# Token names as a 257th column of the expert rows, and score units of one batch with two head pairs in different row halves

### What is the reference?

```python
q = (xn @ Wq).reshape(b, n, HEADS, DIM_HEAD).transpose(0, 2, 1, 3) * scale
k, v = jnp.split(cn @ Wkv, 2, axis=-1)
sim = jnp.einsum('bhid,bjd->bhij', q, k) + mask[:, None, :, :]
attn = jax.nn.softmax(sim, axis=-1)
out = jnp.einsum('bhij,bjd->bhid', attn, v)
out = out.transpose(0, 2, 1, 3).reshape(b, n, INNER) @ Wout
```

```python
top_logits, top_idx = jax.lax.top_k(xt @ gate_w, k)
exp_mask = exp_mask * (exp_rank < cap).astype(jnp.int32)
exp_batches = jnp.einsum('nec,nd->ecd', sec_mask, xt)
h = jnp.einsum('ecd,edh->ech', exp_batches, c_fc) + fc_bias
h = jax.nn.gelu(h, approximate=False)
exp_out = jnp.einsum('ech,ehd->ecd', h, c_proj) + proj_bias
out = jnp.einsum('nec,ecd->nd', cb_weight, exp_out)
```

### What was edited?

Each normed token row gets the token's name as a 257th column (XN_ROWS), so that one scatter carries both. The name differs between a token's two choices, so the column is rewritten between the first 8 scatters and the second 8. The scatter of names, its wait and its load fall away. There are three `slots_in`, one for each expert layer, which GpSimd's queue fills with blanks and names during the first stage. The names of the first blocks are loaded by small DMAs (128 x 1), those of the other blocks are copied out of the fetched rows by DVE.

```diff
-    XN_ALL = sb("XN_all", [P, TILES, D])
+
+    XN_ROWS = sb("XN_rows", [P, TILES, D + 1])
+    XN_ALL, XN_NAMES = XN_ROWS[:, :, 0:D], XN_ROWS[:, :, D]
...
-    slots_in = nc.dram_tensor("slots_in", (SLOTS + 2 * TOKENS, D), F32).ap()
+    slots_in_of = [nc.dram_tensor(f"slots_in{n}", (SLOTS + 2 * TOKENS, D + 1), F32).ap() for n in range(3)]
     by_choice = nc.dram_tensor("by_choice", (2 * TOKENS + SLOTS + FREE_BLOCKS * P, D), F32).ap()
-    slot_names_of = [nc.dram_tensor(f"slot_names{n}", (SLOTS + 2 * TOKENS, 1), I32).ap() for n in range(3)]
-    CHOICE_NAMES, NO_NAMES, PAD_NAMES = sb("choice_names", [P, 2 * TILES], I32), sb("no_names", [P, 32], I32), sb("pad_names", [P, 32], I32)
+    CHOICE_NAMES, NO_NAMES, PAD_NAMES = sb("choice_names", [P, 2 * TILES]), sb("no_names", [P, 32]), sb("pad_names", [P, 32], I32)
```

```diff
+    def a2_pool(pool):
+
+        blank = W2Q[:].rearrange("p a b -> p (a b)").bitcast(F32)[:, 0:BLANK_ROWS * (D + 1)].rearrange("p (a d) -> p a d", d=D + 1)
+        for n in range(CLEARINGS):
+            first = BLANK_ROWS * n
+            rows = min(BLANK_ROWS, SLOTS // P - first)
+            if n:
+                pool.wait_ge(BLANKS_STORED, 48 * n)
+            nc.gpsimd.tensor_copy(blank[:, 0:rows, D], NO_NAMES[:, first:first + rows]).then_inc(S("blank named"), 1)
+            pool.wait_ge(S("blank named"), n + 1)
+            for slots_in in slots_in_of:
+                nc.gpsimd.dma_start(slots_in[0:SLOTS, :].rearrange("(p a) d -> p a d", p=P)[:, first:first + rows, :],
+                                    blank[:, 0:rows, :]).then_inc(BLANKS_STORED, 16)
 
```

```diff
+        by_products = 1 if capacity else 2
...
-            sp.dma_start(B2[n % 2], rows[0:1, BOTH + HB:EXPERT_ROW].rearrange("o (q p) -> p (o q)", p=P),
-                         allow_slow_non_contiguous=True).then_inc(S(f"w2 {n % 2}"), 16)
+            sp.dma_start(B2[n % 3], rows[:, BOTH + HB:EXPERT_ROW]).then_inc(S(f"w2 {n % 2}"), 16)
...
-                fetch_rows(sp, 1)
-                fetch_rows(sp, 2)
+                for n in range(by_products, 3):
+                    fetch_rows(sp, n)
+                for n in range(by_products):
+                    for u, (at, m) in enumerate(parts):
+                        sp.dma_start(NAMES_FIRST[0:m, n, u:u + 1], slots_in[n * size + at:n * size + at + m, D:D + 1],
+                                     allow_slow_non_contiguous=True).then_inc(S("names of slots"), 16)
...
-                        sp.wait_ge(S("slots turned"), n + 2)
+                        sp.wait_ge(S("slots here"), DC * (n + 2))
...
-                        sp.wait_ge(S("yT"), DC * (n + 1))
+                        sp.wait_ge(S("down"), DC * (n + 1))
+                        if n:
+                            sp.wait_ge(S("y"), n * n_parts)
...
-                    if n == 1:
-                        sp.wait_ge(NAMED, 16 * 2 * TILES * (turn + 1))
-                        sp.wait_ge(S("no names"), 1)
-                        for u, (at, m) in enumerate(parts):
-                            sp.dma_start(NAMES_OF[0:m, u, :],
-                                         slot_names[0:blocks * size, :].rearrange("(b s) o -> s (b o)", s=size)[at:at + m, :],
-                                         allow_slow_non_contiguous=True).then_inc(S("names of slots"), 16)
...
+                    if n == TILES:
+                        pool.wait_ge(S("second names"), 1)
                     nc.gpsimd.indirect_dma_start(slots_in[:, :], bass.IndirectOffsetOnAxis(ap=SLOT_TO[:, n:n + 1], axis=0),
-                                                 XN_ALL[:, n % TILES, :], None).then_inc(SCATTERED, 16)
-                for n in (1, 2):
-                    pool.wait_ge(S(f"rows {n % 2}"), rows_loaded(n))
-                for n in range(2 * TILES):
-                    nc.gpsimd.indirect_dma_start(slot_names[:, :], bass.IndirectOffsetOnAxis(ap=SLOT_TO[:, n:n + 1], axis=0),
-                                                 CHOICE_NAMES[:, n:n + 1], None).then_inc(NAMED, 16)
-                pool.wait_ge(S("names of slots"), 16 * n_parts)
+                                                 XN_ROWS[:, n % TILES, :], None).then_inc(SCATTERED, 16)
                 for n in range(blocks):
...
+                    dve.wait_ge(SCATTERED, 16 * TILES * (2 * turn + 1))
+                    nc.vector.tensor_copy(XN_NAMES, CHOICE_NAMES[:, TILES:2 * TILES]).then_inc(S("second names"), 1)
...
+                def keep_names(n, names):
+                    for u, (at, m) in enumerate(parts):
+                        c.go(nc.vector.tensor_copy(NAMES_OF[0:m, u, n:n + 1], names(u, m)))
 
                 def keep_slots(n):
...
+                    if n >= by_products:
+                        keep_names(n, lambda u, m: ROWS[n % 2][0:m, u, D:D + 1])
...
+                    if n < by_products:
+                        dve.wait_ge(S("names of slots"), 16 * n_parts * by_products)
+                        keep_names(n, lambda u, m: NAMES_FIRST[0:m, n, u:u + 1])
+                        c.settle()
...
-                        nc.vector.tensor_copy(Y[n % 2][0:m, u, :], y_at(u, m)).then_inc(S("y"), 1)
+                        nc.vector.tensor_tensor(Y[n % 2][0:m, u, :], y_at(u, m), B2[n % 3][0:m, :], ALU.add).then_inc(S("y"), 1)
```

```diff
-            nc.vector.tensor_tensor(sm, SCORES[u % 2].rearrange("p (b k) -> p b k", k=KEYS), MASKS[t % 2], ALU.add)\
+            mask = MASKS[t % 2][:, u % PAIRS // 4, :].unsqueeze(1).broadcast_to([P, 2, KEYS])
+            nc.vector.tensor_tensor(sm, PS[:, 0:1024].rearrange("p (r k) -> p r k", r=2)[:, :, 0:KEYS], mask, ALU.add)\
                 .then_inc(S("l0x masked"), 1)
...
-            r, k = p // 4, p % 4
-            if u >= 2:
-                pe.wait_ge(S("l0x masked"), u - 1)
-            for b in range(2):
-                last = nc.tensor.matmul(SCORES[u % 2][:, b * KEYS:(b + 1) * KEYS],
+            b, k = p // 4, p % 4
+            if u:
+                pe.wait_ge(S("l0x masked"), u)
+            for r in range(2):
+                last = nc.tensor.matmul(SCORES[r][:, 0:KEYS],
                                         QTA[64 * r:64 * r + 64, 2 * t + b, 2 * k:2 * k + 2, :].rearrange("p h t -> p (h t)"),
                                         KTA[64 * r:64 * r + 64, t, b * KEYS:(b + 1) * KEYS], start=True, stop=True)
...
-            pe.wait_ge(S("l0x oT"), 2 * (2 * t + r + 1))
+            pe.wait_ge(S("l0x oT"), 4 * (t + 1))
...
-            if n == 0 and t:
-                project(t - 1, 0)
             if n == 2 and t:
                 turn_o(t - 1, 1)
             if n == 4 and t:
+                project(t - 1, 0)
+            if n == 5 and t:
                 project(t - 1, 1)
 
```

More of the change, by code:

```diff
@@ L29 @@
 SLOTS = FREE_BLOCKS * FREE_BLOCK
[L30 to L31 removed]
+BLANK_ROWS = 3
+CLEARINGS = -(-(SLOTS // P) // BLANK_ROWS)
+CLEARED, BLANKS = 16 * 4, 16 * 3 * CLEARINGS
 EPS = 1e-5
@@ L641, in _ @@
             c.go(nc.vector.memset(W1Q[:], 0.0))
+            c.go(nc.vector.memset(W2Q[:], 0.0))
             dve.wait_ge(S("loaded"), 32)
@@ L1202, in _ @@
             a2_load(sp)
+        @block.gpsimd
+        def _(pool):
+            a2_pool(pool)
         @block.vector
@@ L1393, in logits, with gather @@
                             lambda i: GATE_W[:, i * EXPERTS:(i + 1) * EXPERTS], DC).then_inc(S("logits"), 1)
-                def gather_first():
+                def gather(n):
+                    if n:
+                        pe.wait_ge(S("slots here"), DC * n)
                     for t in range(TILES):
-                        pe.wait_ge(S("ones at"), t + 1)
+                        pe.wait_ge(S("ones at"), TILES * n + t + 1)
                         for q in range(DC):
-                            last = nc.tensor.matmul(TURNS5[q][:, 0:size], XN_ALL[:, t, q * P:(q + 1) * P], ONES_AT[:, t, :],
+                            last = nc.tensor.matmul(TURNS5[q][:, 0:size], XN_ALL[:, t, q * P:(q + 1) * P], ONES_AT[n][:, t, :],
                                                     start=(t == 0), stop=(t == TILES - 1))
@@ L1425, in up @@
                         side.sizes_tensor(pe)
-                    if n + 1 < blocks:
+                    if n + 1 < by_products:
+                        gather(n + 1)
+                    elif n + 1 < blocks:
                         turn_slots(n + 1)
@@ L1459, in _ @@
                     .then_inc(S("counts"), 1)
-                gather_first()
+                gather(0)
                 up(0)
@@ L1484, in keep_down @@
                         act.wait_ge(S("down"), DC * n + q + 1)
-                        nc.scalar.activation(YT[n % 2][:, q, :], DOWNS[q][:, 0:size], ACT.Identity, bias=B2[n % 2][:, q:q + 1])\
-                            .then_inc(S("yT"), 1)
+                        nc.scalar.copy(YT[n % 2][:, q, :], DOWNS[q][:, 0:size]).then_inc(S("yT"), 1)
                 for t in range(TILES):
```

89 lines of the change are left out of this document (46 added, 43 removed).

### Where does the old version spend its time?

The page is one execution under the profiler, slowest core; times in us unless marked ns, Lnnn a source line. Parts: engine busy times, 40 slices in busy tenths (PEclk is TensorE's granted clock), DMA queues, the critical chain, the costliest instruction groups (busy, mean ns, idle before and its releaser), DMA issues. The chain is left out here.

```text
span 1999.1 us, 25712 instructions
## 1 busy us (share of the span) xinstructions
PE 1599.0 (80%) x9566; PEld 1138.5 (57%) x9566; DVE 832.1 (42%) x2456; ACT 645.9 (32%) x1447; POOL 323.4 (16%) x336
## 2 busy tenths in 40 slices
PE   5999999964999398613899979956699936985994
PEld 2566777643677154402477756656699813434883
DVE  4663566645211464795466652240011145333111
ACT  2222455510232143324355543412233312311221
POOL 0000000002421174200222100006111111003411
PEclk9999799985999698855899989978899967856997
DMA  6210000005463500000100000006877530003543
GB/s 237 78 57 11 12 12 12 1 0 217 102 222 132 152 2 1 1 1 0 43 22 23 12 1 0 1 22 166 198 252 251 184 116 16 1 9 130 135 164 108
DMA packets 71687, 155.16 MB, mean 78 GB/s; under 512 B 31473, under 2 KB 49900, under 8 KB 60940
## 3 DMA queue, kind: packets, MB, share of 16 engines
q1 hardware_dynamic: 63499, 135.66, 21.8%
q0 software_dynamic: 8064, 17.86, 2.4%
HBM read 129.18 MB, written 24.31 MB: 77 GB/s over the span
## 5 line engine op out<-in xcount | busy, mean ns | idle before, releaser
L348 PE MATMUL PS<-work 128*128 128x160 f32 (+3 forms) x2368 | 457.9, 352 | 30.7 <-DMA work<-l2f_experts 24.1
L348 PEld LDWEIGHTS PS<-work 128*128 128x128 f32 (+1 forms) x2368 | 376.4, 192 | 95.9 <-DMA work<-l2f_experts 27.3
L348 PE MATMUL PS<-params,work 128*128 128x256 f32 (+1 forms) x768 | 177.6, 378 | 38.7 <-DVE X L1821 19.6
L1365 POOL DMA_INDIRECT slots_in<-XN_all,work x48 | 46.6, 970 | 843.9 <-DVE work L1601 830.1
L1502 ACT ACTIVATE work<-PS,work 128x160 f32<-128x160 f32 (+2 forms) x288 | 127.2, 444 | 167.5 <-PE PS L348 148.3
L348 PEld LDWEIGHTS PS<-params,work 128*128 128x128 f32 x768 | 134.0, 194 | 64.6 <-issue 29.5
L1618 DVE COPY work<-PS 128x256 f32<-128x256 f32 (+2 forms) x88 | 32.1, 414 | 321.3 <-PE PS L1446 321.3
L1376 POOL DMA_INDIRECT by_choice<-work x88 | 84.4, 959 | 354.9 <-DVE work L1618 268.2
L348 PE MATMUL PS<-params,XNT_all 128*128 128x512 f32 (+1 forms) x288 | 125.6, 586 | 0.7 <-ACT XNT_all L2373 0.7
L1611 DVE COPY work<-PS 128x160 f32<-128x160 f32 (+2 forms) x72 | 24.5, 382 | 178.3 <-PE PS L1409 151.1
L1485 ACT ACTIVATE work<-PS,work 128x160 f32<-128x160 f32 (+2 forms) x72 | 32.0, 444 | 205.0 <-PE PS L348 205.0
(11 more groups left out here) (389 smaller groups left out, 2510.2 us busy)
## 6 DMA issues: line engine op xcount, KB each, us to landing
work<-l2f_experts SPq DMA_DIRECT2D x40, 1024.0 KB, 7.1
work<-l0f_experts SPq DMA_DIRECT2D x16, 1024.0 KB, 10.6
work<-l3f_experts SPq DMA_DIRECT2D x16, 1024.0 KB, 6.1
work<-ctxT SPq DMA_DIRECT2D x18, 512.0 KB, 5.0
work<-by_choice SPq DMA_DIRECT2D x24, 256.0 KB, 5.0
work<-slots_in SPq DMA_DIRECT2D x47, 128.0 KB, 6.9
params<-params_a SPq DMA_DIRECT2D x1, 5696.0 KB, 21.8
params<-params_e SPq DMA_DIRECT2D x4, 1088.5 KB, 7.9
```

The lines of the kernel that those rows point to most:

```text
L348: last = nc.tensor.matmul(out_, lhsT(i), rhs(i), start=(first and i == 0), stop=(last_ and i == n - 1))
L1365: nc.gpsimd.indirect_dma_start(slots_in[:, :], bass.IndirectOffsetOnAxis(ap=SLOT_TO[:, n:n + 1], axis=0), XN_ALL[:, n % TILES, :], None).t ...
```

### How fast was the old version?

| what | value |
|---|---|
| runs | 2000.06, 2004.26, 2012.15 us (median 2004.26) |
| profiled execution | 2000.88 us, its span 1999.1 us |
| TensorE busy | 1599.0 us (80%) |
| VectorE, ScalarE, GpSimd busy | 832.1, 645.9, 323.4 us |
| mean granted TensorE clock | 0.868 of full speed |
| moved by DMA | 155.16 MB, mean 78 GB/s |
| first attention | 190 to 384 us of the span |
| l0f, l2f, l3f | 458 to 688, 1321 to 1632, 1802 to 1999 us |

### What happened to the run time?

New time over old: 0.9856, so faster.

The changed kernel takes 1978.66 us (median of four runs, 1975.35 to 1980.17); the kernel before, beside it, 2007.97 us. The ratio is 0.9856, 95% interval 0.9819 to 0.9894: faster by 1.4%. The forecast was 1993 us, faster by 0.6%, in a range of 1970 to 2014. The profiled executions are 1999.1 and 1976.1 us long (span), so 23.0 of the 29 us between the medians can be read from them; the rest is how far the other runs of before lie above its profiled one.

A forecast was written before the change was run, and what follows sets the result against it. TensorE was taken as busy nearly everywhere, with holes waiting for transfers. Terms +0.8 - 15.7 + 1.8 + 1.8 + 1.1 - 1.0 = -11.2 us gave 1989.7 profiled, 1993 us median, range 1970 to 2014.

The forecast's parts named there:

- rival C: First attention: the two waits hide and TensorE's saving counts whole, -24 instead of +0.8 us, total 1968; chance 0.12.
- Row halves side by side: First attention's scores: two products in different row halves overlap, saving 0.43 us per unit, bounds 0 and 0.48.
- The tile: First attention at full clock: 23.8 us per tile of eight units against 22.96, seven tiles cost +5.9 us.
- the lost score buffer: First attention: without the double buffer, scores wait for the previous unit's mask addition; n = 1 takes 3.4, n = 6 3.9 us.
- The first tile: First attention at half clock, bound by TensorE: about 25.6 us instead of 30.7, -5.1 us.
- Rival D: First attention: holes in TensorE's work make the clock rise later; one tile longer gives 2004 us, two 2016; chance 0.09.
- The start of l2f: First product near 1365 instead of 1356.77, first down product about 1383.4 against 1382.93; the 11.15 us hole gives nothing.
- The fourth block of l2f: Its product starts at 1398.1 instead of 1413.78 if its weights are there: -15.7 us, bounds 0 and -20.
- rival B: l2f: the late weight load does not depend on the names, so the -15.7 us is lost, total 2009; chance 0.12.
- The rest of l2f: Down bias and pace of l2f: remaining waits for weights sum to 7.9 us; between -3 and +3, taken as -1 us.
- l0f and l3f: Second block's rows come later after the break between scatters 8 and 9, +1.8 us each; names' copies +1.1 over both.
- Rival A: First attention: row halves do not run side by side, +20 instead of +0.8 us, total 2012; chance 0.12.

The follow-up runs named there:

- same_half: The changed kernel with both score products of a unit back in one row half; ratio 0.9990 to the kernel before, span 2011.4 us.
- dve_later: The changed kernel with VectorE's second-half division one unit later and residual sum two units later; ratio 0.9784 to the kernel before, median 1963.69 us.
- two_buffers: The changed kernel with two score buffers again, scores waiting for the mask addition of unit u - 2; ratio 0.9875 to the kernel before, span 1977.8 us.
- extra_names: The changed kernel with 16 indirect stores of 4-byte names per expert layer put back, into an unread tensor; ratio 0.9995 to the kernel before, span 2001.9 us.

### Why was the prediction right, and where its sizes were off?

The direction held, and most of the mechanisms. The gain was twice the forecast in the profiled executions (-23.0 us against -11.2) and 2.6 times by the medians (29.3 against 11.3). The median of 1978.66 lies in the stated range, but below the 1983 to 2003 us that the prediction gave to its own forecast; that is the side of rival C, and C did not happen. What brought it there is above all a short half-clock stretch that no term and no rival had; that the total stayed in the range all the same was luck.

- Row halves side by side: 0.43 per unit taken, 1.13 - 0.70 = 0.43 measured. Shown by same_half.
- The tile: 23.8 forecast, 23.65 measured, and not by chance: the unit n = 1 takes 3.26 (3.4 forecast), n = 6 3.78 (3.9), the two with a projection 3.67 and 3.60 (3.55). The prediction named VectorE's work in front of the mask addition, and dve_later shows that this order costs 2.4 us per tile. It also blamed the lost score buffer, and that was wrong: two_buffers shows that ScalarE waits as long without it.
- Why these two calls cost nothing before the change is read from the traces and was not tested by a run. The division at n = 1 ran while TensorE did the projection of n = 0, as the earlier trace rows shows it for the like pair at n = 5 and n = 4; the projection of n = 0 is gone from there. The residual sum at n = 6 did not wait before the change (the row at 287.42 below); now the second projection stands just ahead of it, at n = 5, and it waits 3.08 us for that (303.00 above).
- The first tile: -5.1 forecast, -10.3 measured, from the turn of unit 0 to that of unit 8 (225.29 - 194.02 = 31.27 before, 214.30 - 193.35 = 20.95 after). This is the term that was sized wrong most: it assumed half clock for the whole tile, and half clock ended after 6.8 us. Rival D had the clock rise later because TensorE has gaps; it rose earlier. From 193.0 to 199.3 TensorE was busy 5.43 us after the change and 5.28 before it, so its busy time there does not tell the two apart.

```profile
194.02 1.12 PE L1081 MATMUL PS<-constants,work 128*128 128x128 f32 x4 [2.07 <-ACT work L930]
...
225.29 0.66 PE L1081 MATMUL PS<-constants,work 128*128 128x128 f32 x4
...
287.42 0.42 DVE L812 TENSOR_TENSOR X<-X,PS 128x256 f32<-128x256 f32 x1
```

```profile
193.00:199.30 6.30, 5.28 (x15) 3.60 (x16) 2.83 (x6) 3.61 (x12) 0.00 (x0) 0.50 0.00 0
```

```profile
193.35 1.12 PE L1093 MATMUL PS<-constants,work 128*128 128x128 f32 x4 [1.35 <-ACT work L943]
...
214.30 0.66 PE L1093 MATMUL PS<-constants,work 128*128 128x128 f32 x4 [0.47 <-ACT work L943]
```

- The start of l2f: first product at 1365 forecast on before's time scale, 1363.02 + 3.7 = 1366.7 measured. Down product +0.5 forecast, +0.2 measured. Two misses cancel here: the first product came 1.7 us later than forecast, and from it to the down product there are 16.4 us where the prediction has 18.4, of which its own parts (7.5, 4.4 and 4.9) explain only 16.8.
- The fourth block of l2f: -15.7 forecast, -15.9 measured. That the names' stores delay the weights, which was only argued, is shown by extra_names, so rival B falls.
- The rest of l2f was put at -1 and came to -4.0. Of it 1.2 lies in the waits for weights (7.9 and 6.7 us) and 1.3 in TensorE's wait for its own sequencer at the layer's end (7.7 and 6.4 us). An estimate of some 2 us is the clock: before the change it had fallen in the hole, and the product behind it takes 3.57 us where the same twelve matmuls now take 1.90 (1394.18 above). The prediction counted the hole and not the half clock that followed it.
- l0f and l3f: +2.35 each forecast (1.8 and the names' copies), +1.2 each measured. The break between scatters 8 and 9 is 2.08 and 2.33 us against 2.1 forecast, and the rows come 2.1 us later in both layers; some 0.9 us is regained behind them, and no run took apart where. The copies of three names take 0.27 us together, and the slot copies start 0.19 us after the first of them, against 0.55 forecast. The prediction's sign that these holes would be about 2 us longer failed.
- Two readings of the earlier trace rows were wrong. The clock was not at its upper level almost throughout: its mean of 0.868 makes about a quarter of the span half clock. And the one slice with a 7 for TensorE has an 8 for the clock, not a 9.
- Rival A (no overlap) and C (the waits hide) did not happen: score groups are 0.70, and the waits are there.

Open: why the clock rises earlier with the row halves, and why some executions have another 10.2 us of half clock at the end of the stage. No run took these apart.

### What carries over to other kernels?

When work on the busiest engine is shortened or moved, look at what other engines did meanwhile: after the change two calls on VectorE, and not the buffer that was given up, set the pace, and moving these two calls won 2.4 us per tile. Look also for many tiny stores beside large loads: 2048 stores of 4 bytes in l2f held back megabytes of weights. And wait for no more than the next step needs: putting the wait for the scatters on GpSimd won nothing in one piece, since the rows came as late as before, and with two pieces the median lies some 10 us below that of the changed kernel.

### What did the runs show of the hardware?

Two matmuls of 64 rows x 256 columns of float32 in different row halves, into different banks, take 0.70 us together, and 1.13 us in the same half (same_half, also into two banks). TensorE's clock rose from 1.2 to 2.4 GHz after 6.8 us in the nine profiled kernels that use the halves together and after 30.7 us in the three that do not, though TensorE was about equally busy from 193.0 to 199.3 in the changed kernel and the one before (5.43 and 5.28 us); the cause is open. While 16 indirect stores of 128 x 4 bytes were under way in l2f, a weight load landed after 22.1 us instead of 6.7. An indirect store of 128 rows of 1028 bytes is seen landed 1.6 us after its end in l0f (492.3 to 493.9) and 6.1 us in l2f, where 4 MB of weights load beside it.
